# One of eight token tiles sums its states through ScalarE and a PSUM heap, with a new schedule of the side stages

## The chip, the cores and the metric

The kernel runs on 8 cores of one Trainium2 chip. The batch of 8 sequences is split so that each core computes one sequence of 1024 tokens; the cores run the same program and exchange nothing. The metric is the time on the device, in microseconds (us), of the slowest of the eight cores. The time before is the median of 3 runs, 358.01 us (357.45 to 358.66).

## The reference, cut to what matters

A block of a Mamba layer with a feed-forward net, and a mixture of eight experts beside it, both added to the input. Each sequence has 1024 tokens of 256 channels; the inner width DI is 512 and each inner channel keeps 16 states.

```python
xs, z = split(xn @ in_proj_w.T)             # 512 + 512 channels
xs = silu(causal_conv4(xs) + conv_b)
dt_r, Bm, Cm = split(xs @ x_proj_w.T)        # 16 + 16 + 16
dt = softplus(dt_r @ dt_proj_w.T + dt_proj_b)
def step(h, inp):                            # h: 512 channels x 16 states
    h = exp(dt_t * A) * h + dt_t * B_t * xs_t
    return h, sum over n of h[:, n] * C_t[n]
y = (scan(step) + D * xs) * silu(z)
h = layernorm(y @ out_proj_w.T + xn)
f = layernorm(leaky(h @ ffn_w1.T + b1) @ ffn_w2.T + b2 + h)
moe = sum over 8 experts of gate_e * (gelu(xn @ w1_e + b1_e) @ w2_e + b2_e)   # top 2 gates
out = x + f + moe
```

The change touches the sum over n (the 16 states) and the gate silu(z).

## The kernel before, in words

**Pieces and tiles.** A core's 1024 tokens are 8 tiles of 128 (tile 0 to 7), in three pieces: tiles 0 and 1, tiles 2 to 5, tiles 6 and 7. For each piece the recurrence runs state by state (16) and channel block by channel block (4 blocks of 128 channels on the partitions, tokens along the free axis): 64 scans of 256, 512 and 256 tokens, 192 in all. A scan's number is called its slot: the first piece has slots 0 to 63, the second 64 to 127, the last 128 to 191.

**One scan and the sum behind it.** ScalarE makes the decay `dA` of a scan (line 1118, five scans ahead in the first and last piece, three in the second). GpSimd (POOL in the profile) makes the input term `bu` (line 1381, one product of 1024 columns at a time, at most three ahead). VectorE (DVE) scans (line 905). When the four blocks of a state are scanned, TensorE (PE) turns each tile of it, four 128x128 transposes into a PSUM buffer `hT` (`turn`, line 588; two buffers). VectorE then adds the turned tile times the column of C for that state to the running sum `y` (`add_up`, line 918): one sum for each state and tile, 128 in all, 32 of them in the last piece. `y` begins as the skip term D * xs (turned by `skip`, line 625, and copied out by ScalarE, line 1250), is multiplied by the gate at the end (GpSimd, line 1468; for the last two tiles VectorE, line 1044), turned back (`turn_y`, line 720), copied by ScalarE to `yT` (`keep_y`, line 1271), and goes into the output projection (`project_out`, line 725).

**Side stages.** Beside the scans every engine has streams of other work: `pre` (input projection, convolution taps, dt, B and C for the next piece), `side` and `post` (gate projection z, then for the piece just scanned: output projection, layer norms, the two feed-forward layers), and `moe` (routing, gates, first expert layer, GELU, multiplication by the gates on GpSimd, second expert layer). The experts work on halves of 512 tokens; the second half's second layer (`pe_m2`, line 885) runs in the last piece, and so do the output projection and the feed-forward net of the second piece. What is left for the last two tiles after the last scan is the stream `late`.

**What sets the order.** Each engine's program is written out in one order. The table `SLOT` gives each side step a due time in slots, and `weave` puts the steps between the scans:

```python
def go(self):
    self.due = max(self.due, next(self.pieces, NEVER))
...
for slot in range(FIRST, BEHIND + STEPS):
    main(slot)
    while min(st.due for st in streams) < slot + 1:
        min(streams, key=lambda st: st.due).go()
```

So a step with due time 46.1 stands behind all main work of slot 46 and ahead of that of slot 47; a due time smaller than that of the step before it in the same stream counts as that one's. Slots are places in the queues, not times: engines run ahead of each other as far as the semaphores let them, and a step whose semaphore is not there yet holds everything behind it on its engine. All transfers are issued by SyncE (SP) in such an order too.

## Time and profile before

| | |
|---|---|
| median of 3 runs | 358.01 us (357.45 to 358.66) |
| the profiled execution's own time | 360.2 us |
| its span on the slowest core (core 5) | 358.4 us |
| spans of the eight cores | 345.3 to 358.4 us |
| mean granted TensorE clock of the cores | 0.822 (core 5) to 0.895 (core 7) |
| first scan of core 5 starts | 32.2 us |
| second piece: its first scan starts | 125.1 us |
| last piece: first scan starts, last scan starts | 259.1 us, 332.7 us |

The profile shows one execution on core 5. A granted clock of 1.00 is TensorE at 2.4 GHz and 0.50 is 1.2 GHz; means between them mix stretches at different clocks. PE is TensorE's matmuls, PEld its weight loads, DVE VectorE, ACT ScalarE, POOL GpSimd. A single-precision matmul that is no transpose shows as two matmul records, a transpose as one. In a timeline the number in brackets is the idle time ahead of the instruction and what ended it. Start times of an engine's neighbouring instructions give its pitch; single durations overlap by some 0.1 us.

### The profile page before, as it was taken

The page shows a single profiled execution, that of the slowest core. Times are in us where ns is not written, and L with a number is a line of the kernel's source. Part 1 is how long each engine was busy: PE and PEld are TensorE (multiplying, and loading weights), DVE is VectorE, ACT ScalarE, POOL GpSimd, SP SyncE. Part 2 cuts the span into 40 slices and gives each one's busy share as a digit, 9 for nine tenths or more (in the row PEclk, how much of TensorE's full clock was granted, in tenths as well). Part 3 has the DMA queues.
Part 4 walks back from the last instruction along what each step waited for, and adds up shares of the span by engine and source line. Part 5 has one row for each costly group of instructions (what it writes and reads, how often), then busy time and mean ns, then how long its engine had stood idle before and what let it go on. Part 6 is the DMA issues. An engine that isn't in the chain of part 4 may idle for free.

```text
span 358.4 us, 4004 instructions; the slowest of 8 cores (345.3 to 358.4 us)
## 1 busy us (share of the span) xinstructions
PE 293.8 (82%) x1254; PEld 204.6 (57%) x1254; DVE 288.3 (80%) x458; ACT 203.5 (57%) x367; POOL 226.6 (63%) x195
## 2 busy tenths in 40 slices
PE   4859899988969959989989788856589499998775
PEld 3644354443545647867877644433367376787564
DVE  2574996866876688699899989999996899998623
ACT  1486658888698344258774435647744465544121
POOL 3238543059976769488296959676889785553311
PEclk9998886877877765888877979985569789999899
DMA  6915682010014650000311102101562110000100
GB/s 144 231 51 132 143 236 75 30 35 0 15 42 109 117 88 30 29 2 0 91 45 44 30 31 47 41 32 59 100 78 65 53 60 30 0 2 0 59 2 29
DMA packets 15765, 21.56 MB, mean 60 GB/s; under 512 B 2616, under 2 KB 10336, under 8 KB 15488
## 3 DMA queue, kind: packets, MB, share of 16 engines
q1 hardware_dynamic: 15744, 21.31, 24.1%
q8 instruction: 10, 0.16, 0.2%
q14 instruction: 11, 0.09, 0.1%
HBM read 20.16 MB, written 1.15 MB: 59 GB/s over the span
## 4 chain that ended last, share of the span: by engine, by line
PE 40%; DVE 25%; ACT 16%; issue 10%; POOL 5%; DMA 2%; SPq 1%; DVEq 0%; POOLq 0%; ACTq 0%
DVE hrows L905 14%; DVE y L918 8%; PE hT L588 6%; PE side_ps L714 5%; PE moe_ps L864 4%; PE side_ps L725 4%; PE pre_ps L606 3%; POOL bu L1381 3%; PE moe_ps L885 3%; PE side_ps L742 2%; ACT dA L1118 2%; DMA bconv_s<-in_bconv 2%; ACT hid L1364 2%; POOL hid L1539 1%; PE side_ps L720 1%
## 5 line engine op out<-in xcount | busy, mean ns | idle before, releaser
L1381 POOL TENSOR_TENSOR bu<-xs,bbc 128x1024 f32<-128x1024 f32 (+2 forms) x66 | 151.1, 2297 | 31.4 <-DVE hrows L905 23.8
L1118 ACT ACTIVATE dA<-dt,nega 128x256 f32<-128x256 f32 (+1 forms) x180 | 92.6, 544 | 59.8 <-DVE hrows L905 59.4
L905 DVE TENSOR_TENSOR_SCAN hrows<-dA,carry,bu 128x256 f32<-128x256 f32 (+1 forms) x124 | 120.7, 993 | 0.8 <-POOL bu L1381 0.8
L588 PE MATMUL hT<-ident,hrows 128*128 128x128 f32 x512 | 93.6, 327 | 29.3 <-DVE y L918 14.5
L918 DVE SCALAR_TENSOR_TENSOR y<-hT,cT,y 128x512 f32<-128x512 f32 x128 | 93.3, 730 | 23.0 <-PE hT L588 22.9
L588 PEld LDWEIGHTS hT<-ident,hrows 128*128 128x128 f32 x512 | 72.4, 167 | 63.3 <-DVE hrows L905 25.2
L905 DVE TENSOR_TENSOR_SCAN hrows<-dA,bu 128x256 f32<-128x256 f32 x56 | 36.1, 676 | 13.2 <-ACT dA L1118 10.7
L864 PE MATMUL moe_ps<-xnT,m_s 128*128 128x512 f32 x64 | 36.8, 704 | 3.5 <-ACT hid L1352 2.3
L885 PE MATMUL moe_ps<-m_s,hid 128*128 128x256 f32 x128 | 33.6, 413 | 0.0
L885 PEld LDWEIGHTS moe_ps<-m_s,hid 128*128 128x128 f32 x128 | 26.4, 210 | 4.1
L1539 POOL TENSOR_TENSOR hid<-hid,grow 128x512 f32<-128x512 f32 x16 | 21.0, 1327 | 11.5 <-DMA grow<-g_rows 10.5
L864 PEld LDWEIGHTS moe_ps<-xnT,m_s 128*128 128x128 f32 x64 | 12.8, 221 | 15.9 <-issue 10.8
L714 PE MATMUL side_ps<-win_s,xnT 128*128 128x512 f32 x32 | 20.9, 791 | 0.3 <-ACT gz L1278 0.2
L1352 ACT ACTIVATE hid<-moe_ps,mb_s 128x512 f32<-128x512 f32 x16 | 10.9, 681 | 13.9 <-PE moe_ps L864 13.9
L606 PE MATMUL pre_ps<-xnT,win_s 128*128 128x256 f32 (+1 forms) x28 | 12.3, 593 | 4.3 <-DMA bconv_s<-in_bconv 1.9
L1389 POOL COPY carry<-hrows 128x4 f32<-128x4 f32 x32 | 6.2, 193 | 14.5 <-DVE hrows L905 14.5
L725 PE MATMUL side_ps<-wout_s,yT 128*128 128x256 f32 x48 | 13.8, 439 | 1.4 <-ACT yT L1271 1.4
L1489 POOL TENSOR_TENSOR post_rs<-post_ve,mhalf 128x1 f32<-128x1 f32 x4 | 2.2, 554 | 18.2 <-DVE post_ve L1038 18.2
L742 PE MATMUL side_ps<-h1T,f_s 128*128 128x256 f32 (+1 forms) x32 | 12.3, 521 | 0.8 <-ACT h1T L1301 0.4
L957 DVE SCALAR_TENSOR_TENSOR pre_ps<-xpad,wconv_s,pre_ps 128x256 f32<-128x256 f32 (+1 forms) x14 | 7.9, 563 | 5.9 <-ACT pre_ps L1142 5.6
L750 PE MATMUL side_ps<-f_s,yT 128*128 128x256 f32 x48 | 12.1, 399 | 0.0
L725 PEld LDWEIGHTS side_ps<-wout_s,yT 128*128 128x128 f32 x48 | 10.1, 221 | 3.5 <-ACT yT L1271 2.1
(213 smaller groups left out, 384.8 us busy)
## 6 DMA issues: line engine op xcount, KB each, us to landing
bbc<-b_rows SPq DMA_DIRECT2D x31, 256.0 KB, 3.8
grow<-g_rows SPq DMA_DIRECT2D x16, 256.0 KB, 3.8
m_s<-in_m SPq DMA_DIRECT2D x2, 1024.0 KB, 11.7
win_s<-in_win SPq DMA_DIRECT2D x2, 512.0 KB, 7.7
f_s<-in_f SPq DMA_DIRECT2D x2, 512.0 KB, 13.1
xres<-in_x SPq DMA_DIRECT2D x1, 1024.0 KB, 13.7
out_y<-h SPq DMA_DIRECT2D x3, 256.0 KB, 2.2
xn<-in_x SPq DMA_DIRECT2D x2, 256.0 KB, 5.8
```

The source lines that it names most:

```text
L588: t = pe.transpose(hT[i % NHT][:, g * P:(g + 1) * P], hrows[:, (q * G + g) % (GROUPS * G), at:at + P], ident[:, :])
L606: t = pe.matmul(bank[:, i * W[k]:(i + 1) * W[k]], win_s[:, kk, g * P:(g + 1) * P], xnT[:, kk, tokens(k)], start=(kk == 0), stop=(kk == K - 1))
L714: t = pe.matmul(side_ps[:, :], xnT[:, kk, j * P:(j + 1) * P], win_s[:, kk, DI:2 * DI], start=(kk == 0), stop=(kk == K - 1))
L725: pe.matmul(bank[:, n * DM:(n + 1) * DM], yT[:, g, j % J * P:(j % J + 1) * P], wout_s[:, g, :], start=(g == 0), stop=False)
L742: t = pe.matmul(bank[:, i * W[k]:(i + 1) * W[k]], f1_s[:, kk, m * P:(m + 1) * P], h1T[:, kk, h_held(k)], start=(kk == 0), stop=(kk == K - 1))
L864: t = pe.matmul(moe_ps[:, :], m1_s[:, ex, kk, :], xnT[:, kk, m * T:(m + 1) * T], start=(kk == 0), stop=(kk == K - 1))
L885: t = pe.matmul(bank, hid[:, ex, n * P:(n + 1) * P], m2_s[:, ex, :], start=False, stop=(ex == E - 1))
L905: dve.tensor_tensor_scan(hrows[:, s % (GROUPS * G), 0:W[k]], dA_tile(s), bu_tile(i)[:, r, :], carry[:, n, g:g + 1] if k else 0.0, ALU.mult ...
L918: dve.scalar_tensor_tensor(out=y[:, j % RING, :], in0=hT[i % NHT][:, :], scalar=cT[:, j, n:n + 1], in1=y[:, j % RING, :], op0=ALU.mult, op ...
L1118: act.activation(dA_tile(s), dt[:, g, held(k)], ACT.Exp, scale=nega[:, g, n:n + 1]).then_inc(s_dA, 1)
L1381: pool.tensor_tensor(bu_tile(i), xs[:, blk, held(k)], b_row(q).unsqueeze(1).to_broadcast([P, n, W[k]]), ALU.mult).then_inc(s_bu, 1)
L1539: pool.tensor_tensor(hid[:, ex, :], hid[:, ex, :], grow[i % 2][:, :], ALU.mult).then_inc(s_mg, 1)
```

## The change

Tile 6, the first of the last piece, no longer sums on VectorE. For each state ScalarE multiplies the turned tile by the column of C into an SBUF buffer (`scale`, due one slot behind the turn), and TensorE turns that back with four transposes that accumulate into one PSUM bank, the heap (`turn_back`, due six slots behind the turn; the bank is `pre_ps`). The heap is begun by the skip term, now a plain product with the identity, issued behind `turn_c` at slot 129. At the end VectorE multiplies the heap by the gate straight into `yT` (`direct`); the gate of tile 6 is therefore projected channel-first (16 records of 128 columns instead of 4 of 512). For tile 6 the copy out of the skip, `turn_y` and `keep_y` fall away. The number of `add_up` on VectorE falls from 128 to 112.

The whole of `SLOT` is new as well. The entries that the prediction speaks of, and the new code:

```diff
 SLOT = {
...
-    "pe_turn_x": ((-19.48, 2.47), (45.61,)),
+    "pe_turn_x": ((-58.36, -55.13), (55.93,)),
...
-    "pe_skip": ((38.47, 45.96, 47, 50.49), (88.5, 89.42)),
-    "pe_turn_c": ((34.05,), (94.51,)),
-    "pe_z": ((-1, 6.01, 6.03, 11.08, 52.01, 56.01, 58.52, 60.51),),
+    "pe_skip": ((40.05, 45.18, 10.12, -6.37), (94.44, 129.36)),
+    "pe_turn_c": ((47.06,), (107.78,)),
+    "pe_z": ((-15.9, 3.01, 6.5, -8.93, 55.9, 59.52, 44.83, 62.38),),
...
-    "pe_m2": ((73, 71.05, 75.01, 79.51, 83.03, 91.53, 93.54, 97.55), (150, 160, 169.98, 175.01, 186.5, 184.04, 175.04, 190.51)),
+    "pe_m2": ((72.01, 73.04, 75.55, 78.49, 83.16, 91.63, 92.25, 96.77), (150.99, 157.94, 171.94, 178.99, 189.6, 191.13, 133.6, 147.54)),
-    "act_turn_x": ((-14.1, -6.5), (54.01,)),
+    "act_turn_x": ((-34, -0.81), (48.98,)),
...
-    "act_dt": ((25.5, 27.48, 34.53, 36.51), (85.05, 87.04)),
-    "act_soft": ((29.01, 38.5), (88.51,)),
+    "act_dt": ((27.67, 32.68, 37.34, 39.33), (66.72, 93.84)),
+    "act_soft": ((-0.4, 18.6), (14.14,)),
...
-    "act_norm2": ((96.01,), (189, 194.49)),
+    "act_norm2": ((101.17,), (110.75, 143.05)),
...
-    "pool_soft": ((30.98, 40.49), (96.43,)),
-    "dve_cT": ((48.11,), (95.98,)),
+    "pool_soft": ((38.63, 24.48), (99.48,)),
+    "dve_cT": ((50.46,), (123.39,)),
...
-    "dve_top": ((27.52,), (103.6,)),
-    "dve_sum": ((36.98,), (104.53,)),
+    "dve_top": ((22.7,), (103.69,)),
+    "dve_sum": ((46.1,), (111.5,)),
...
-    "pool_u": ((38.52, 48.5), (98.44,)),
+    "pool_u": ((44.06, 26.86), (46.92,)),
...
-    "pool_mask": ((32.99,), (65.01,)),
+    "pool_mask": ((46.15,), (109.9,)),
...
-    "sp_rest": ((-7.99, -5.92, -5, -2.53, 2.5, 8.49, 14.53, 15.53, 17.54, 15.05),),
-    "sp_b": ((42.47,), (76.98,)),
+    "sp_rest": ((-46.02, -50.97, -50.52, -32.92, -1.47, 30.04, 3.01, -22.46, -16.48, -32.02),),
+    "sp_b": ((22.87,), (118.97,)),
...
+    "scale": ((1.51,),),
+    "back": ((6.94,),),
 }
...
+    DIRECT = (6,)
...
+        scaled = [y[:, 0, :], sb("scaled1", [P, DI])[:, :]]
+        heap = {6: pre_ps}
...
             def turn(i):
                 q, j = TURNS[i]
                 w.wait_ge(s_scan, G * (q + 1))
-                w.wait_ge(s_sum, i - NHT + 1)
+                if i - NHT in SUMS:
+                    w.wait_ge(s_sum, SUMS.index(i - NHT) + 1)
+                elif i - NHT in BACKS:
+                    w.wait_ge(s_scaled, BACKS.index(i - NHT) + 1)
...
+            def turn_back(i):
+                q, j = TURNS[i]
+                b = BACKS.index(i)
+                w.wait_ge(s_scaled, b + 1)
+                for g in range(G):
+                    t = pe.matmul(heap[j][:, g * P:(g + 1) * P], scaled[b % 2][:, g * P:(g + 1) * P], ident[:, :],
+                                  start=False, stop=(q % DS == DS - 1 and g == G - 1), is_transpose=True)
+                t.then_inc(s_back, 1)
...
             def late():
                 yield BEHIND
-                for n, j in enumerate(TILES[LAST]):
-                    w.wait_ge(s_lyz, n + 1)
-                    turn_y(j, dA[n])
+                w.wait_ge(s_lyz, 1)
+                turn_y(NJ - 1, dA[1])
...
+            def direct(j):
+                w.wait_ge(s_szm, (1, NM)[piece_of(j) == LAST])
+                w.wait_ge(s_back, backed(j))
+                w.wait_ge(s_f2mm, EDGES[piece_of(j)] // 2)
+                w.wait_ge(s_skip, EDGES[min(piece_of(j) + 2, NP)])
+                dve.tensor_tensor(yT[:, :, j % J * P:(j % J + 1) * P], heap[j][:, :].rearrange("p (g t) -> p g t", g=G),
+                                  gz[:, j, :].rearrange("p (g t) -> p g t", g=G), ALU.mult).then_inc(s_yTd, 1)
...
+            def scale(i):
+                q, j = TURNS[i]
+                b = BACKS.index(i)
+                w.wait_ge(s_hT, i + 1)
+                w.wait_ge(s_cT, q // DS + 1)
+                w.wait_ge(s_back, b - 1)
+                act.activation(scaled[b % 2], hT[i % NHT][:, :], ACT.Copy, scale=cT[:, j, q % DS:q % DS + 1]).then_inc(s_scaled, 1)
```

## Rows read from the trace of the kernel before

**Rows 1.** The page's part 1: busy us, share of the span, instructions.

```profile
PE 293.8 (82%) x1254; PEld 204.6 (57%) x1254; DVE 288.3 (80%) x458; ACT 203.5 (57%) x367; POOL 226.6 (63%) x195
```

**Rows 2.** Busy time by stretch, the three pieces: us, PE, PEld, DVE, ACT, POOL, PEclk.

```profile
36.40:124.50 88.10, 78.11 (x267) 43.48 (x268) 66.51 (x117) 66.11 (x116) 54.28 (x45) 0.77 0.31 80
...
125.00:259.00 134.00, 108.74 (x473) 79.79 (x471) 124.81 (x153) 75.18 (x115) 99.36 (x78) 0.76 0.18 44
259.00:336.00 77.00, 65.62 (x336) 51.38 (x336) 70.85 (x121) 37.68 (x82) 53.96 (x37) 0.91 0.17 39
```

**Rows 3.** Busy time by stretch inside the last piece, same columns as rows 2.

```profile
259.00:268.00 9.00, 7.52 (x32) 5.74 (x33) 9.00 (x15) 3.38 (x9) 7.90 (x7) 0.62 0.66 91
268.00:278.00 10.00, 9.12 (x54) 7.64 (x53) 6.44 (x12) 4.92 (x11) 9.64 (x6) 1.00 0.24 64
278.00:288.40 10.40, 5.52 (x31) 4.24 (x29) 9.35 (x20) 6.08 (x13) 8.68 (x9) 0.73 0.18 62
288.40:300.00 11.60, 10.82 (x52) 7.88 (x52) 10.98 (x17) 7.71 (x16) 8.64 (x4) 0.95 0.16 50
300.00:312.00 12.00, 11.14 (x56) 7.85 (x55) 12.00 (x20) 6.35 (x14) 6.85 (x4) 1.00 0.00 1
312.00:324.00 12.00, 10.76 (x66) 9.23 (x63) 12.00 (x20) 5.40 (x13) 5.71 (x3) 1.00 0.01 1
324.00:333.40 9.40, 9.40 (x50) 7.98 (x48) 8.48 (x19) 3.84 (x8) 4.88 (x7) 1.00 0.00 0
```

**Rows 4.** Timeline of DVE, last piece: start, us, line, operation.

```profile
302.68 0.72 DVE L918 SCALAR_TENSOR_TENSOR y<-hT,cT,y 128x512 f32<-128x512 f32 x1
303.32 1.38 DVE L905 TENSOR_TENSOR_SCAN hrows<-dA,carry,bu 128x256 f32<-128x256 f32 x2
304.62 0.72 DVE L918 SCALAR_TENSOR_TENSOR y<-hT,cT,y 128x512 f32<-128x512 f32 x1
```

**Rows 5.** Timeline of PE, last piece: a pair of turns and what follows.

```profile
311.73 1.04 PE L588 MATMUL hT<-ident,hrows 128*128 128x128 f32 x8
312.60 1.89 PE L750 MATMUL side_ps<-f_s,yT 128*128 128x256 f32 x8
```

**Rows 6.** Groups by line and form: busy us, mean ns, idle before.

```profile
L1226 ACT ACTIVATE yT<-xs,d_s 128x512 f32<-128x512 f32 x4 | 2.7, 714 | 0.0
L1250 ACT ACTIVATE y<-pre_ps 128x512 f32<-128x512 f32 x6 | 3.5, 587 | 1.2 <-PE pre_ps L625 1.2
L1381 POOL TENSOR_TENSOR bu<-xs,bbc 128x1024 f32<-128x1024 f32 x63 | 148.5, 2363 | 31.4 <-DVE hrows L905 23.8 <-DMA bbc<-b_rows 7.6
L1447 POOL TENSOR_TENSOR xs<-xs,dt 128x1024 f32<-128x1024 f32 x3 | 7.1, 2364 | 0.0
```

**Rows 7.** Timeline of DVE, first piece: scans and copies with the waits ahead of them.

```profile
32.24 2.43 DVE L905 TENSOR_TENSOR_SCAN hrows<-dA,bu 128x256 f32<-128x256 f32 x4 [4.22 <-ACT dA L1118]
...
67.73 1.27 DVE L905 TENSOR_TENSOR_SCAN hrows<-dA,bu 128x256 f32<-128x256 f32 x2 [0.74 <-ACT dA L1118]
...
74.48 1.27 DVE L905 TENSOR_TENSOR_SCAN hrows<-dA,bu 128x256 f32<-128x256 f32 x2 [2.51 <-POOL bu L1381]
...
85.30 0.69 DVE L905 TENSOR_TENSOR_SCAN hrows<-dA,bu 128x256 f32<-128x256 f32 x1 [2.51 <-ACT dA L1118]
...
101.85 0.23 DVE L999 COPY cT<-pre_ps 128x64 f32<-128x64 f32 x1 [2.03 <-PE pre_ps L635]
```

**Rows 8.** Timeline of PE and DVE behind the last scan.

```profile
333.43 1.30 PE L588 MATMUL hT<-ident,hrows 128*128 128x128 f32 x8
...
335.85 1.28 DVE L1044 TENSOR_TENSOR y<-y,gz 128x512 f32<-128x512 f32 x2
...
337.93 3.42 PE L725 MATMUL dA<-wout_s,yT 128*128 128x256 f32 x8
...
341.41 1.89 PE L725 MATMUL pre_ps<-wout_s,yT 128*128 128x256 f32 x8
```

**Rows 9.** Busy time of a stretch in which TensorE only turns; columns as rows 2.

```profile
240.00:259.00 19.00, 11.10 (x40) 7.15 (x40) 19.00 (x21) 13.34 (x18) 14.54 (x10) 0.50 0.33 69
```

More of the change, by code:

```diff
@@ L204, in build_block, with heaped @@
     XD = (0, 0, T // 2)
+    DIRECT = (6,)
+    def heaped(j):
+        return sum(i not in DIRECT for i in range(j + 1))
+    SKIPS = [j for k in range(NP) for j in sorted(TILES[k], key=lambda j: (k == LAST and j in DIRECT, j))]
     b_dram = nc.dram_tensor("b_rows", [DS, L], F32).ap()
@@ L320, in build_block @@
         s_bu, s_dA, s_scan, s_carry, s_hT, s_sum = (sem(n) for n in ("bu", "dA", "scan", "carry", "hT", "sum"))
+        s_scaled, s_back, s_yTd = (sem(n) for n in ("scaled", "back", "yTd"))
         (s_prest, s_preve, s_prers, s_xn, s_tr, s_xnT, s_inp, s_xpad, s_tap, s_conv, s_pconv, s_xs, s_xd, s_xpmm, s_brows,
@@ L345, in turned, with backed @@
             return sum(len(TILES[i // DS]) for i in range(q + 1))
+        SUMS = [i for i, (_, j) in enumerate(TURNS) if j not in DIRECT]
+        BACKS = [i for i, (_, j) in enumerate(TURNS) if j in DIRECT]
+        SCALE_AT = {slot + int(SLOT["scale"][0][0]): i for slot, i in TURN_AT.items() if i in BACKS}
+        BACK_AT = {slot + int(SLOT["back"][0][0]): i for slot, i in TURN_AT.items() if i in BACKS}
         def summed(j):
-            return TURNS.index(((piece_of(j) + 1) * DS - 1, j)) + 1
+            return SUMS.index(TURNS.index(((piece_of(j) + 1) * DS - 1, j))) + 1
+        def backed(j):
+            return BACKS.index(TURNS.index(((piece_of(j) + 1) * DS - 1, j))) + 1
         SOFT = (((0,), (1,), tuple(range(2, G))), *(tuple(tuple(range(i, i + 2 * T // W[k])) for i in range(0, G, 2 * T // W[k]))
@@ L363, in build_block @@
         BU = [(q, g, n) for q in range(NQ) for g, n in products(q)]
-        def bu_of(s):
-            q, g = divmod(s, G)
-            return next((i, g - g0) for i, (at, g0, n) in enumerate(BU) if at == q and g0 <= g < g0 + n)
-        BU_OF = [bu_of(s) for s in range(TOTAL)]
+        BU_OF = [(i, r) for i, (_, _, n) in enumerate(BU) for r in range(n)]
         def bu_upto(q):
@@ L436, in meets @@
                 return other == at_bank and (s not in OWN or lo < at + W[s // STEPS] and at < lo + W[o // STEPS])
-            return max((o for o in range(first) if meets(o)), default=-1)
+            return next((o for o in reversed(range(first)) if meets(o)), -1)
         DA_BEFORE = [dA_before(s) for s in range(TOTAL)]
@@ L594, in main @@
                     turn(TURN_AT[slot])
+                if slot in BACK_AT:
+                    turn_back(BACK_AT[slot])
             def turn_x(k, kks, bank):
@@ L705, in pre @@
                     yield SLOT["pe_turn_c"][k - 1][0]
-                    w.wait_ge(s_yin, EDGES[k + 1])
+                    w.wait_ge(s_yin, heaped(EDGES[k + 1] - 1))
                     turn_c(k, pre_ps)
+                    for j in TILES[k]:
+                        if j in DIRECT:
+                            yield next(at)
+                            w.wait_ge(s_cT, k + 1)
+                            skip(k, j, heap[j])
             def project_z(j):
@@ L1126, in main @@
                     made[0] += 1
+                if slot in SCALE_AT:
+                    scale(SCALE_AT[slot])
             def window(at):
@@ L1322, in late @@
                 yield BEHIND
-                for n, j in enumerate(TILES[LAST]):
-                    keep_y(j, dA[n])
+                keep_y(NJ - 1, dA[1])
                 for n, j in enumerate(TILES[LAST]):
@@ L1463, in post @@
                 for k in range(LAST):
-                    for j, at in zip(TILES[k], SLOT["pool_yz"][k]):
+                    for j, at in zip([j for j in TILES[k] if j not in DIRECT], SLOT["pool_yz"][k]):
                         yield at
```

157 lines of the change are left out of this document (88 added, 69 removed).

## The prediction

> **What bounds the kernel now.** I read the page's busy shares first: PE and DVE are both busy for four fifths of the span, ACT and POOL less [rows 1]. Such a share averages over three pieces with different limits, so the windows come next [rows 2]. In the first piece DVE works 66.5 of 88.1 us: neither engine is full, and DVE's timeline shows single waits, each with the engine that ended it [rows 7]. In the second piece DVE works 124.8 of 134 us and sets the pace. In the last piece DVE works 70.9 of 77 us and PE 65.6; this is where the change takes sums away. Cut finer [rows 3], that piece has two parts. From 288.4 to 333.4 us (slots 150 to 191) DVE is busy 10.98 + 12.00 + 12.00 + 8.48 = 43.5 of 45.0 us, and PE 10.82 + 11.14 + 10.76 + 9.40 = 42.1: both are full. From 259.0 to 288.4 (slots 128 to 149) DVE works 24.8 and PE 22.2 of 29.4 us; most of PE's pause is in the third stretch (5.5 of 10.4 us), where the layer norm of the second piece has to come through before there is more side work, and its granted clock falls to 0.73.
>
> **What a sum costs on each engine.** On DVE a sum starts at 302.68, a pair of scans at 303.32, the next sum at 304.62 [rows 4]: 0.64 us for a sum, 1.30 for two scans. A state of the last piece is four scans and two sums, 3.88 us; with one sum 3.24. Sixteen sums less are 10.2 us of DVE. On PE eight transposes start at 311.73 and the next work at 312.60 [rows 5]: 0.87 us at granted clock 1.00, so four cost 0.435, and the sixteen turn-backs 7.0 us. The skip of tile 6, now plain products, shows as eight records of 128 columns, 0.87 us at that pitch, and it now stands inside the last piece; its gate projection has the same number of columns as before and counts nothing. ACT's scaling is not in the trace; a copy out of PSUM takes 0.59 us and one with a scale per partition 0.71 [rows 6]. I take 0.71, the row with the scale: 16 x 0.71 = 11.4 us on an engine that has 39 of 77 us free in this piece [rows 2]. It stands behind the decay of five scans ahead, and the next turn of tile 6 is four slots later, so I cost its latency at nothing as long as ACT isn't held up by a copy for a side stage. Where it is, PE's next turn waits too, a path that the sum on DVE did not have.
>
> **Last piece, term F.** In slots 150 to 191 there are 10.5 turn-backs: PE 42.1 + 10.5 x 0.435 = 46.7 us, DVE 43.5 - 10.5 x 0.64 = 36.8. The bound passes from DVE to PE, and the part gets longer, 45.0 to 46.7. In slots 128 to 149 DVE loses five sums (3.2 us), while PE gets three turn-backs and the skip, 2.2 us, of which its pause holds all. I take -3.5 there: the pause shrinks as DVE comes faster to the norm. Together -1.8. Bounds: DVE stays the bound and all is gained, -10.2; PE does 7.9 us more and keeps all its pauses, +7.9. I stay near zero because both engines are full in the longer part. The four half tiles of the experts' second layer now stand together ahead of the last turns (pe_m2, 189.6 to 191.13); as PE is behind by then, they cost what they cost wherever they stand. ACT's last norm calls (now all at 188.82) stand ahead of the last two scalings and wait for POOL's root; those half tiles on PE cover that.
>
> **Behind the last scan, term G.** Before, PE's last turns start at 333.43 and the output projection at 337.93 [rows 8]: two sums, two gates (1.28 us), two turns and two copies in a row. Then the first tile's projection takes 3.42 us where the second takes 1.89. After it, one sum and one gate are on that path; tile 6 waits for one scaling, one turn-back and one product on DVE, and no copy. Worked out by these durations its projection starts some 3.3 us behind the last turns, not 4.5: -1.2. If the pause is short enough that it also runs at the higher clock, 1.5 more. I take -1.8, bounds -2.7 and 0.
>
> **The new schedule, first piece.** Five steps matter.
> A: the first scan waits 4.22 us for a decay [rows 7], because ACT takes the copy of the second turned x first (act_turn_x at -6.5) and PE makes it behind a projection. Now PE turns x early and ACT copies at -0.81, behind five decays. But POOL's first products and the taps behind keep their pace, so I take -0.5; bounds 0 and -4.2.
> B: at slot 28 DVE waits 2.51 us for POOL, which sat waiting for the routing maximum, due on DVE at 27.52; now it is due at 22.7. At slot 36 it waits 2.51 us for a decay: ACT was held by POOL's addition for dt. At slot 24 it waits 0.74 us for ACT's SiLU window, now one copy shorter. Of these 5.8 us I take -4.0, as a removed wait uncovers the next engine (PE is 89% busy here); bounds 0 and -5.8.
> C: a new wait. DVE's sum over the gates, due at 46.1, needs POOL's masking at 46.15, and that now stands behind three long products (pool_u, pool_soft) that moved to 44.06. From the end of scan 35 POOL has six products of 2.36 us (the first addition, two bu, those three) and two short copies, 14.9 us, until the mask; DVE needs 11 scans and five sums, 9.8. Everything behind it on DVE, the scans included, stands 5.1 us. In return the wait for C's transpose (2.03) goes, as PE and ACT catch up meanwhile, and so do some of PE's short ones. I take +1.0; bounds -3.0 and +5.1.
> D: z of the second half moves from slot 52 to 55.9 on PE, which bunches it with the third piece's input projection: between +2 and -2, taken as 0.
> E: SP. Five weight loads go from slots 8 to 18 to slot 30, behind the B rows of piece two, whose wait for ACT's copy holds the queue as before; first used at slot 62, they are covered. The B rows of piece three go from slot 77 to 119, so the loads of bbc behind them no longer stand; DVE never waited for those, so 0. The gates' write at 43.95 holds the loads of states 15 and 16 until ACT's copy at slot 47; POOL needs them at slot 56, so 0. Second piece: nothing of weight moves, 0, between +2 and -3.
>
> **The sum.** -1.8 (F) - 1.8 (G) - 0.5 (A) - 4.0 (B) + 1.0 (C) = -7.1. The profiled execution took 360.2 us, 1.8 of them outside its span; it lies 2.2 above the median of the runs shown. I set the sum against its own time, 353.1, and carry the difference to the median: 358.0 - 7.1 = 351.
>
> **The rivals.**
> 1. Slower: the clock. PE's 65.6 us in the last piece ran at a mean granted 0.91, 59.7 us at full clock; with 7.9 more, 67.6. If steadier work gets it a granted 0.81, they take 83.5 us, with four of pauses 87.5 against 77: F is +10.5, and with the other terms (-5.3) the time is 363. It decides below a granted 0.87, where F reaches +5.3 (67.6 / 0.87 + 4 = 82). For it: the first two pieces run at 0.77 and 0.76. Against: where PE is densest in the last piece, it is granted 1.00 [rows 3].
> 2. The turn-backs don't hold the clock. From 240 to 259 us PE only turns, is busy 11.1 of 19 us, and is granted 0.50, the level of 1.2 GHz [rows 9]. If the added transposes run at that level, four cost 0.87 and F is +5.2: 358. Against: the turns between matmuls ran at 1.00 [rows 5]. The Trainium skill states as a rule, in TensorE: Matmul & The Clock Gate, Part 4: PE-mode transpose, that work in transpose mode doesn't lift the clock to the full rate; by that rule this rival is the time, and the change adds just such work. Rows 9 agree with it, but PE also paused there, so they can't tell the kind of work from its amount.
> 3. DVE stays the bound, PE finding room in its pauses: F about -9, the time 344. Against: the 42.1 of 45.0 us.
> 4. The schedule gives nothing: B's waits come back elsewhere (-1.0) and C costs 4: 357. For it: three engines pass work in a ring here, and the first piece is where each waits for the other. That the change does less than it says lies here too: a tile whose sum waits on ACT's queue behind side copies.
>
> **How the numbers follow.** Forecast 0.50, rival 1 0.13, rival 2 0.12, rival 3 0.10, rival 4 0.15. A measurement of this kernel tells about 0.3%, 1.1 us, from no change. Faster: 0.50 + 0.10 + 0.08 of rival 4 + 0.04 of rival 2 = 0.72; same: 0.04 of each of the two = 0.08; slower: the rest, 0.20. The range goes from rival 3's 344 up past rivals 2 and 4, to 360, and leaves out most of rival 1 and the far end of 3. Forecast alone: 346 to 356.
>
> **What would show it.** Right: in the last piece PE over 90% busy and DVE under 85%, sums on DVE 112; turn-backs near 0.44 us for four at clock 1.00; no wait of DVE at slots 28 and 36, one of 3 to 5 us ahead of the gates' sum with POOL as its releaser; from the last turns to the output projection 3.3 us. Wrong: the last piece under 70 us (rival 3) or over 79 (rival 1), turn-backs at 0.87 (rival 2), or a first piece as long as before (rival 4).

## The result, and the profile after

The changed kernel takes 342.75 us, the median of 4 runs (342.47 to 345.97), against 358.34 for the kernel before beside it: ratio 0.959, interval 0.952 to 0.967, some 15.6 us less. The forecast was 351 with a range of 344 to 360. The direction was right, and the gain is twice the one forecast: the measured time lies below the range, near the 344 of rival 3, though not for that rival's reason, as the stretches show. The times given below are medians of all executions of a kernel; of the kernel before the profiled execution (360.2 us) was one of the slower ones, so its stretches are compared on several cores, and at a like granted clock where that matters.

The profiled execution took 342.47 us; its span on core 5 is 340.7. The page's part 1 answers to [rows 1]:

```profile
PE 288.5 (85%) x1330; PEld 205.8 (60%) x1330; DVE 276.6 (81%) x442; ACT 210.2 (62%) x381; POOL 228.7 (67%) x195
```

PE shows 76 more matmul records and is busy 5.3 us less: a record of a turn took 313 ns on the mean instead of 327, at a mean granted clock of 0.854 instead of 0.822. DVE lost 11.7 us. The next view is the busy time by stretch, for the first piece (less its rim), the second, and the last up to the last turns; it answers to [rows 2].

```profile
30.00:118.00 88.00, 78.56 (x283) 43.48 (x281) 69.20 (x119) 67.71 (x120) 59.14 (x48) 0.79 0.42 85
118.00:244.00 126.00, 104.83 (x481) 77.07 (x481) 123.26 (x155) 74.82 (x114) 99.50 (x77) 0.79 0.23 49
245.90:318.40 72.50, 67.55 (x393) 56.83 (x394) 59.02 (x101) 45.13 (x96) 53.02 (x37) 0.96 0.23 39
```

The second window runs 1.9 us ahead of the second piece. In the piece itself, 119.9 to 245.9 us, DVE does nearly the same work as before (123.1 us, before 124.8), but the piece is 126 us long instead of 134: of DVE's 9.2 us of waits 2.9 are left. That is the row the forecast got wrong. Cut finer, the last piece answers to [rows 3]:

```profile
266.00:274.10 8.10, 5.20 (x43) 4.35 (x42) 8.06 (x20) 6.68 (x15) 7.59 (x8) 1.00 0.43 70
274.10:285.00 10.90, 10.90 (x58) 7.95 (x57) 9.85 (x16) 8.46 (x18) 10.90 (x5) 1.00 0.25 50
285.00:295.00 10.00, 10.00 (x60) 7.68 (x59) 10.00 (x17) 9.02 (x20) 7.18 (x4) 1.00 0.11 27
295.00:305.00 10.00, 10.00 (x67) 9.13 (x66) 8.50 (x14) 6.85 (x16) 5.01 (x3) 1.00 0.00 0
305.00:312.70 7.70, 7.70 (x51) 6.99 (x50) 7.23 (x17) 2.39 (x5) 1.57 (x4) 1.00 0.01 2
312.70:318.40 5.70, 5.70 (x30) 4.98 (x28) 1.38 (x3) 2.65 (x5) 3.51 (x4) 1.00 0.00 0
```

From slot 150 (274.1) to the last turns (318.4) PE has no gap, at granted clock 1.00. Ahead of it, in the stretch where PE was idle for 4.9 of 10.4 us before, at granted clock 0.73, it is now idle for 2.9 of 8.1 us, at 1.00.

The same stretches, read from the starts of the scans in DVE's timeline (us; the last column is the granted clock of slots 24 to 64):

| core | to first scan | 0-24 | 24-64 | 64-80 | 80-128 | 128-150 | 150-191 | behind 191 | clock |
|---|---|---|---|---|---|---|---|---|---|
| before, 5 | 32.2 | 35.5 | 57.4 | 37.8 | 96.2 | 29.8 | 43.8 | 25.8 | 0.76 |
| before, 0 | 31.3 | 35.5 | 52.7 | 36.4 | 95.7 | 32.0 | 45.7 | 27.2 | 0.93 |
| before, 7 | 29.1 | 35.5 | 52.7 | 35.8 | 93.1 | 29.8 | 43.6 | 25.7 | 0.92 |
| after, 5 | 30.0 | 37.9 | 52.0 | 31.2 | 94.9 | 28.2 | 38.6 | 28.0 | 0.81 |
| after, 0 | 29.2 | 38.0 | 52.0 | 31.8 | 94.7 | 27.5 | 38.6 | 28.0 | 0.79 |

On core 5 that is -2.2, +2.4, -5.4, -6.6, -1.3, -1.6, -5.2, +2.2: together -17.7, the difference of the spans. Cores differ by the clock that they are granted. Before, cores 4 and 5 were granted 0.76 in slots 24 to 64 and the other six 0.92 or 0.93; in the execution after, all eight were granted 0.78 to 0.81. Core 5 was the last in before with a low clock in its first two pieces; its last piece was one of the shortest. Slots 64 to 80 are shorter by 3.9 to 6.6 us on every core.

### The profile page after: what moved, and what is told of

It is laid out like the page before. It is cut to its first block and busy times, and to the rows that moved or that the text cites. A ratio compares the mean times of both kernels' runs of the same rounds, so it can differ in the third digit from the quotient of the medians.

```text
span 340.7 us, 4155 instructions; the slowest of 8 cores (338.2 to 340.7 us)
## 1 busy us (share of the span) xinstructions
PE 288.5 (85%) x1330; PEld 205.8 (60%) x1330; DVE 276.6 (81%) x442; ACT 210.2 (62%) x381; POOL 228.7 (67%) x195
## 5 line engine op out<-in xcount | busy, mean ns | idle before, releaser
L611 PE MATMUL hT<-ident,hrows 128*128 128x128 f32 x512 | 88.0, 313 | 23.8 <-DVE y L974 18.2
L611 PEld LDWEIGHTS hT<-ident,hrows 128*128 128x128 f32 x512 | 69.3, 160 | 53.4 <-DVE y L974 21.0
L974 DVE SCALAR_TENSOR_TENSOR y<-hT,cT,y 128x512 f32<-128x512 f32 x112 | 81.8, 730 | 14.5 <-PE hT L611 14.4
L1616 POOL TENSOR_TENSOR hid<-hid,grow 128x512 f32<-128x512 f32 x16 | 21.1, 1326 | 11.8 <-DMA grow<-g_rows 10.6
L941 PEld LDWEIGHTS moe_ps<-m_s,hid 128*128 128x128 f32 x128 | 25.8, 206 | 3.7
L765 PE MATMUL side_ps<-win_s,xnT 128*128 128x512 f32 x28 | 17.2, 748 | 1.7 <-ACT gz L1356 1.7
L776 PE MATMUL side_ps<-wout_s,yT 128*128 128x256 f32 x48 | 12.3, 402 | 0.2 <-ACT yT L1349 0.2
L765 PEld LDWEIGHTS side_ps<-win_s,xnT 128*128 128x128 f32 x28 | 5.8, 225 | 8.0 <-issue 4.9
```

Source lines behind the costliest of these rows:

```text
L611: t = pe.transpose(hT[i % NHT][:, g * P:(g + 1) * P], hrows[:, (q * G + g) % (GROUPS * G), at:at + P], ident[:, :])
L765: t = pe.matmul(side_ps[:, :], xnT[:, kk, j * P:(j + 1) * P], win_s[:, kk, DI:2 * DI], start=(kk == 0), stop=(kk == K - 1))
L776: pe.matmul(bank[:, n * DM:(n + 1) * DM], yT[:, g, j % J * P:(j % J + 1) * P], wout_s[:, g, :], start=(g == 0), stop=False)
L941: t = pe.matmul(bank, hid[:, ex, n * P:(n + 1) * P], m2_s[:, ex, :], start=False, stop=(ex == E - 1))
L974: dve.scalar_tensor_tensor(out=y[:, j % RING, :], in0=hT[i % NHT][:, :], scalar=cT[:, j, n:n + 1], in1=y[:, j % RING, :], op0=ALU.mult, op ...
L1616: pool.tensor_tensor(hid[:, ex, :], hid[:, ex, :], grow[i % 2][:, :], ALU.mult).then_inc(s_mg, 1)
```

## The experiments

**What each part brings.** Four kernels take the change apart: the new sum alone, the new schedule alone, and each with only the first two pieces' entries of the schedule new.

```diff
 new sum alone:        code of the change, SLOT of before (skip of tile 6 at 129.36)
 schedule alone:       code of before, SLOT of the change (both skips at 94.44)
 first two pieces:     as schedule alone, but pe_turn_y[1], pe_out[1], pe_f1[1], pe_f2[1],
                       pe_m2[1] and the other entries of the last piece as before
 sum and first two:    code of the change, those entries of the last piece as before
```

> The changed sum of tile 6 (scaling, turn-backs, gate product) with the schedule of the kernel before; only the skip of tile 6 stands at slot 129.36 as in the change. Theory S (the schedule of the first two pieces brought most): the first two pieces stay as before (first scan of slot 128 near 259 us on a core at the low clock), the last piece ends on PE with all eight half tiles of the experts still ahead of the last turns, and the time is 354 to 360, ratio 0.99 to 1.005. Theory D (the sum taken off VectorE brought most): 346 to 350, ratio 0.965 to 0.98.

Measured 358.66 us (353.67 to 359.9) beside 358.84 for before (352.8 to 361.17): no change that these executions show. Theory S.

> The kernel before with the new schedule and all sums still on VectorE; the skips of both last tiles stand at 94.44. Theory S: slots 0 to 127 take what they take in the changed kernel (first scan of slot 128 near 246 us instead of 259), the last piece is bound by VectorE as before (74 to 77 us), time 344 to 349, ratio 0.96 to 0.975. Theory D: the schedule is there to serve the new sum and alone gives little, 354 to 358, ratio 0.99 to 1.0.

Measured 354.41. Slots 0 to 127 behave as S says (first scan of slot 128 at 243.2 to 246.2 us), but the time is D's: the last piece got longer. From the last scan to the end it takes 31.5 to 33.1 us instead of 25.7 to 27.2. DVE's timeline on core 4, behind the last scan, and PE's in front of the turns that it waits for:

```profile
327.10 0.75 DVE L918 SCALAR_TENSOR_TENSOR y<-hT,cT,y 128x512 f32<-128x512 f32 x1 [5.30 <-PE hT L588]
```

```profile
320.85 1.89 PE L885 MATMUL moe_ps<-m_s,hid 128*128 128x256 f32 x8
...
323.01 3.62 PE L885 MATMUL moe_ps<-m_s,hid 128*128 128x256 f32 x16
326.46 1.04 PE L588 MATMUL hT<-ident,hrows 128*128 128x128 f32 x8
```

This is the bunch of half tiles ahead of the last turns. With all sums on DVE, PE had room for them under DVE's work (on this core it is busy for 38.6 of 43.9 us in slots 150 to 191), and behind the last scan they cost in full.

> The kernel before with the new schedule for everything that belongs to the first two pieces; the side stages of the last piece (output projection, norms and feed-forward net of the second piece, second layer of the second expert half) keep their old due times, and all sums stay on VectorE. Theory S: slots 0 to 127 as in the run with the whole schedule, the last piece 77 us as before, time 345 to 350, ratio 0.965 to 0.98; within 1 us of the whole schedule alone. Theory D: 354 to 358. If the whole schedule alone is faster than this one by over 1.5 us, the new places of the last piece's stages count for themselves.

Measured 349.33: S, and 5.1 us faster than the whole schedule alone, so without the sum that they were laid out for, the new places of the last piece's stages cost some 5 us.

> The fourth cell of the table: new schedule in the first two pieces, the changed sum of tile 6, and the old due times for the side stages of the last piece. The same without the changed sum took 349.33, the whole change 342.75. Theory W (the sum and the new places of the last piece's stages need each other: the sum alone gave nothing with the old schedule, the new places alone cost 5): 346 to 349. Theory U (the parts add up, the sum is worth some 7 us once the first pieces are in order): 341.5 to 344.5.

Measured 348.53: W. The interval of its ratio to the kernel before is 0.969 to 0.983, that of the change 0.952 to 0.967. The table of medians (the kernel before has 358 to 359 beside each of them):

| | old places, old sum | new places, old sum | old places, new sum | new places, new sum |
|---|---|---|---|---|
| first two pieces old | 358.8 | not run | 358.66 | not run |
| first two pieces new | 349.33 | 354.41 | 348.53 | 342.75 |

The first two pieces' schedule brings 9.5 us. The sum brings 0.8 in the old places, which is within the scatter of the executions, and 11.7 in the new ones. DVE's timeline of the last piece in the run with the sum and the old places (core 4) shows where part of its saved work goes:

```profile
258.47 0.75 DVE L974 SCALAR_TENSOR_TENSOR y<-hT,cT,y 128x512 f32<-128x512 f32 x1 [4.28 <-PE hT L611]
...
267.73 0.75 DVE L1073 BATCH_NORM_STATS2 post_st<-h 128x6 f32<-128x256 f32 x2 [3.34 <-ACT h L1370]
...
303.96 0.75 DVE L1073 BATCH_NORM_STATS2 post_st<-h 128x6 f32<-128x256 f32 x2 [1.60 <-ACT h L1396]
```

The old due times are slots, and with a sum less per state DVE comes to a slot sooner; the residual sums that its norm statistics need still come at PE's and ACT's pace. So DVE stands at statistics that were once on time (in the kernel before the longest wait for them on this core is 0.16 us). In the change they are due at 142.46 and 186.91 instead of 137.53 and 176.98, and neither wait is there. This is a part of the 5.8 us between the two kernels: up to the last scan DVE waits 5.3 us at statistics on this core and 7.6 us for turns, the first line shown among them; in the change on the same core it waits 3.4 us for turns, 4.0 for a decay and nothing at statistics. The eight half tiles stand at their old places in this run as well, which has a price of its own (below).

**The second piece.** In the kernel before, DVE's timeline of slots 64 to 80 on core 5 shows these waits, which the prediction did not look at (the first stands just ahead of the scan of slot 64, which starts at 125.14):

```profile
124.47 0.75 DVE L918 SCALAR_TENSOR_TENSOR y<-hT,cT,y 128x512 f32<-128x512 f32 x1 [1.19 <-PE hT L588]
...
128.74 0.75 DVE L918 SCALAR_TENSOR_TENSOR y<-hT,cT,y 128x512 f32<-128x512 f32 x1 [1.15 <-PE hT L588]
...
137.86 1.28 DVE L905 TENSOR_TENSOR_SCAN hrows<-dA,carry,bu 128x512 f32<-128x512 f32 x1 [0.75 <-POOL bu L1381]
...
146.00 0.75 DVE L918 SCALAR_TENSOR_TENSOR y<-hT,cT,y 128x512 f32<-128x512 f32 x1 [3.19 <-PE hT L588]
```

PE's timeline there shows the second block of the third piece's input projection ahead of a turn, and PE then waiting for the scans that it had itself held up. Behind this wait the first block of the output projection takes 3.78 us, where its second takes 2.28, and the turn behind both is the one that DVE waits 3.19 us for:

```profile
124.22 3.62 PE L606 MATMUL pre_ps<-xnT,win_s 128*128 128x256 f32 x8
127.64 1.84 PE L588 MATMUL hT<-ident,hrows 128*128 128x128 f32 x8
133.51 1.97 PE L588 MATMUL hT<-ident,hrows 128*128 128x128 f32 x8 [4.03 <-DVE hrows L905]
...
138.89 3.78 PE L725 MATMUL side_ps<-wout_s,yT 128*128 128x256 f32 x8
...
145.26 1.22 PE L588 MATMUL hT<-ident,hrows 128*128 128x128 f32 x8
```

After, the block stands behind one more turn, and PE waits 1.05:

```profile
119.89 1.09 PE L611 MATMUL hT<-ident,hrows 128*128 128x128 f32 x4
120.77 3.02 PE L641 MATMUL pre_ps<-xnT,win_s 128*128 128x256 f32 x8
123.62 0.70 PE L611 MATMUL hT<-ident,hrows 128*128 128x128 f32 x4
125.38 1.39 PE L611 MATMUL hT<-ident,hrows 128*128 128x128 f32 x8 [1.05 <-DVE hrows L961]
```

Five runs move this block's three links (PE's projection, ACT's copy, DVE's six taps) in the kernel before, and back in the changed one.

```diff
-    "pe_in": (..., (59.52, 63.95)),
+    "pe_in": (..., (59.52, 65.74)),                 # link 1
-    "act_in": (..., (61.53, 63.56)),
+    "act_in": (..., (61.53, 65.97)),                # link 2
-    "dve_tap": (..., (..., 65.51, 72.54, 65.54, 66.55, 68.57, 69.53)),
+    "dve_tap": (..., (..., 69.05, 65.12, 43.06, 72.55, 50.86, 79.95)),   # link 3
```

> The kernel before with one entry of the schedule changed: the second block of the third piece's input projection (eight matmuls on PE, 3.6 us) goes from slot 63.95 to 65.74, behind one more turn. Theory P (the second piece was long since VectorE waited for turns that stood behind this block): the waits for PE at slots 64 to 72 (1.19, 1.15 and 3.19 us before) fall below 1 us together and the time goes down by 3 to 5 us, ratio 0.985 to 0.992. Rival R (the waits come from PE's general lag, made up of many entries, and from its clock): 0 to -1 us, ratio 0.997 to 1.0.

Link 1 alone: 358.89 beside 358.84. The rival's time, but not its reason. On core 4 the waits for PE's turns have almost gone, as theory P said, and another has come:

```profile
122.83 0.49 DVE L957 SCALAR_TENSOR_TENSOR pre_ps<-xpad,wconv_s,pre_ps 128x256 f32<-128x256 f32 x1 [1.87 <-ACT pre_ps L1142]
...
136.53 0.75 DVE L918 SCALAR_TENSOR_TENSOR y<-hT,cT,y 128x512 f32<-128x512 f32 x1 [0.25 <-PE hT L588]
```

The taps, at their old place, now wait for a block that comes later. On the mean of the eight cores slots 64 to 80 take 36.4 us, before 36.3.

> The kernel before with the whole second block of the third piece's convolution moved, not PE's projection alone: projection 63.95 to 65.74, ScalarE's copy 63.56 to 65.97, VectorE's six taps from 65.54-72.54 to 69.05-79.95, as the change has them. Theory K (one chain, PE to ScalarE to VectorE, stood in the way of the turns at slots 64 to 80, and moving PE's link alone passed the wait on to the taps): slots 64 to 80 fall from about 36 to 31.5 to 33 us on every core, and the time by 3 to 5 us, ratio 0.985 to 0.992. Rival R (the waits belong to PE's lag as a whole, from the gate projections and the bias fold ahead): slots 64 to 80 stay at 35 to 37 us, ratio 0.997 to 1.0.

All three links: 352.52 beside 358.12, 5.6 us less. By the times alone this is unclear (the interval of the ratio is 0.979 to 1.005); the stretches tell more. Slots 64 to 80 take 31.2 to 34.2 us on the eight cores, against 35.8 to 37.8, and the whole second piece 125.3 to 128.2, against 128.8 to 133.9. Theory K, though not on every core down to the 31.2 to 31.8 of the change.

> The kernel before with VectorE's six taps of the second block alone moved later (65.54-72.54 to 69.05-79.95), PE's projection at 63.95 and ScalarE's copy at 63.56 as before. The waits of slots 64 to 80 in the kernel before are 4 to 6 us (PE's turns 2.2 to 5.5, ScalarE's copy 0.1 to 0.5, POOL's product 0.8). Theory T (the taps on VectorE were what held it): slots 64 to 80 at 31.5 to 33.5 us, time -4 to -6. Theory L (PE's link is needed too): the waits for turns stay, slots 64 to 80 at 35 to 37, time within 1 us.

> The kernel before with PE's projection of the second block (63.95 to 65.74) and VectorE's taps (to 69.05-79.95) moved, ScalarE's copy left at 63.56. Theory L (PE and VectorE links together do it): slots 64 to 80 at 31.5 to 34 us as with all three moved. Rival S (the copy left early on ScalarE now waits for the later projection and holds the decays behind it): 34.5 to 37 us, with a wait of VectorE for a decay behind slot 64.

Link 3 alone: 355.77 (349.82 to 357.46) beside 359.1, slots 64 to 80 at 32.8 to 34.9. On the mean of the cores that is 2.2 us less than before, where all three links gave 3.2; but the granted clock there was 0.82 to 0.95 too, and 0.69 to 0.83 before. Links 1 and 3 without ACT's copy: 358.06, 34.4 to 35.9, with a wait of DVE for a decay of 1.45 us on core 3: rival S, the copy now holds the decays queued behind it. So it is the chain. Of the two links that were moved alone DVE's does more; ACT's was not moved alone.

> The changed kernel with the second block of the third piece's convolution put back (projection 65.74 to 63.95, ScalarE's copy 65.97 to 63.56, six taps of VectorE to 65.54-72.54), the reverse of the run that moved the chain in the kernel before and gave 5.6. Theory K (this chain stands in the way of the turns): slots 64 to 80 go from 31.2-31.8 back to 34-36 us on every core, the time up by 3 to 5, to 346 to 348. Rival R (the rest of the new schedule took PE's lag away, so the chain no longer matters): under 1 us, 342 to 344.

All three links put back in the changed kernel: 349.07, 6.3 us more (interval of the ratio to the kernel before 0.968 to 0.985, of the change 0.952 to 0.967), slots 64 to 80 at 35.6 to 37.2 on every core and each stretch behind them within 0.7 us of what it was on the mean of the cores. The whole second piece takes 130.6 to 132.7 us, after 125.3 to 126.6: as long as in the kernel before. DVE's waits on core 0:

```profile
124.74 0.75 DVE L974 SCALAR_TENSOR_TENSOR y<-hT,cT,y 128x512 f32<-128x512 f32 x1 [2.65 <-PE hT L611]
...
134.31 1.28 DVE L961 TENSOR_TENSOR_SCAN hrows<-dA,carry,bu 128x512 f32<-128x512 f32 x1 [2.13 <-ACT dA L1183]
```

Eight numbers of the table of due times carry 6 of the 15.6 us.

**PE in the last piece.**

```diff
 fewer:                for g in range(1):                # in turn_back, instead of G
 twice:                for n, g in enumerate(2 * list(range(G))):
 old half tiles:       pe_m2[1] = (150, 160, 169.98, 175.01, 186.5, 184.04, 175.04, 190.51)
```

> The changed kernel with every turn-back of tile 6 issued twice (its sum over states counts each state twice). PE gets 64 more transposes, 7.0 us at 0.109 each, 4.6 of them in slots 150 to 191 and 0.4 behind the last turns. Theory PE: slots 150 to 191 grow from 38.6 to about 43 us and the time by 5 to 7 us, to 347.5 to 350. Rival V: PE still has room, the time grows by under 2 us. Rival clock (transposes lower the granted clock): the granted clock of slots 150 to 191 falls below 1.00 and the time grows by over 8 us.

Measured 349.48, 6.7 more than the change: theory PE. On cores 2 and 3, whose granted clock was down to 0.75 in slots 128 to 149 already, slots 150 to 191 take 45.3 and 45.5 us at 0.93; on the other six they take 42.2 or 42.3 at 1.00, on core 5 with no gap on PE:

```profile
266.20:308.40 42.20, 42.20 (x266) 35.73 (x265) 36.30 (x61) 26.83 (x57) 24.63 (x14) 1.00 0.09 17
```

> The changed kernel with one of the four transposes in each turn-back of tile 6 left out three times (only channel block 0 is added up; blocks 1 to 3 of tile 6 keep only the skip term). PE loses 48 transposes at 0.109 us, 5.2 us, of which 3.4 lie in slots 150 to 191. Theory PE (PE sets the pace of slots 150 to 191): they fall from 38.6 to about 36 us, where VectorE (35.6 busy) becomes the bound, and the time by 3 to 4.5 us, to 338.5 to 340. Rival V (VectorE and the ring of waits set it already): under 1 us, 342 to 343.

Measured 343.71: no gain. The kernel leaves out three of the four transposes of every turn-back. Neither theory: PE has small gaps, the granted clock of slots 150 to 191 is 0.95 to 0.98 on six cores instead of 1.00, and they take 38.7 to 40.2 us; on cores 2 and 3, again down to 0.75 in slots 128 to 149, it is 0.89 and they take 41.1. On core 5:

```profile
265.00:303.70 38.70, 37.40 (x202) 29.95 (x201) 35.73 (x61) 27.82 (x60) 24.75 (x14) 0.97 0.10 21
```

> The changed kernel with the second expert half's second layer at its old due times (150 to 190.51 instead of four half tiles at 189.6 to 191.13). Theory N (with the new sum PE is full from slot 150 on, so a half tile costs the same ahead of the last scan and behind it): slots 150 to 191 get about 5 us longer (38.6 to 43 or 44), the stretch from the last scan to the last turns as much shorter (5.7 to about 1), the time stays within 1.5 us, ratio to the kernel before 0.955 to 0.963. Rival M (the bunch keeps the scans fed and brought part of the gain): 345.5 to 349, ratio 0.964 to 0.975, as the half tiles push turns back and VectorE waits.

Measured 345.19, between the theories (interval 0.951 to 0.980, which by itself does not tell it from the change). Slots 150 to 191 get 2.4 us longer (41.0 to 41.2), and the rest behind the last scan (27.3 to 29.2) is shorter by 0.7 at most. So the bunch behind the last scan is worth some 2 us with the new sum. Spread, PE has gaps of 0.6 us in slots 150 to 191; the runs don't say why it needs the rest longer for the same work.

**First piece.**

```diff
 mask first:           pool_mask[0] 46.15 -> 44.0, pool_gate[0] 14.32 -> 46.2
 old turned x:         pe_turn_x[0] = (-19.48, 2.47), act_turn_x[0] = (-14.1, -6.5)
```

> The changed kernel with POOL's masking of the gates due at 44.0 instead of 46.15, ahead of the long products that moved to 44.06, and the gates' product at 46.2. The prediction's step C put VectorE's wait for it at 5.1 us; the trace of the changed kernel shows 1.90. Theory C (VectorE's queue stands for this wait): the wait goes and slots 24 to 64 get 1 to 2 us shorter, time 340.5 to 342. Rival (PE's turns or a decay are late next): slots 24 to 64 within 0.5 us, 342 to 343.5.

> The changed kernel with the old due times of the second piece's turned x (PE -19.48 and 2.47, ScalarE's copies -14.1 and -6.5), the heart of the prediction's step A. Theory A (early turns free ScalarE for the first decays, gain 0.5 to 2.2): the first scan starts about 2 us later and the time is 343 to 345. Rival A0 (what the first scan gains, the next 24 slots give back, since POOL and the taps keep their pace): the first scan later, slots 0 to 24 shorter by the same, 342 to 343.5.

Measured 344.47 and 343.21, neither to be told from the change by its time. With the mask first, slots 24 to 64 take 52.0 on all cores, as in the change. The wait for POOL is gone, and on core 6 the next sum waits 2.56 us for PE's turn, where it waited 0.55 in the change: the rival. With the old turned x, the first scan comes at 29.3 to 31.7 instead of 27.9 to 30.0 and slots 0 to 24 take 35.9 to 37.8 instead of 37.8 to 38.8: A0. The early turns move time from one stretch to the next.

**Is there more?** ACT's first residual copy of the last piece waits 3.27 us for PE in the changed kernel, with four decays behind it, and DVE waits for these.

```diff
 both copies later:    act_res1[1] (133.56, 140.45) -> (135.95, 142.47), dve_stat1[1] 142.46 -> 143.1
 first copy later:     act_res1[1] (133.56, 140.45) -> (135.95, 140.45)
 norm forward:         act_res1[1] -> (135.95, 141.2), dve_stat1[1] -> 141.9, act_norm1[1] -> (143.5, 144.9),
                       pool_rs1[1] -> 141.95
```

> The changed kernel with one wait of the last piece taken out: ScalarE's first residual copy of the last piece goes from 133.56 to 135.95 and the second from 140.45 to 142.47 (with it VectorE's first norm statistics from 142.46 to 143.1). In the trace of the changed kernel ScalarE waits 3.27 us at this copy for the output projection, with four decays queued behind it, and VectorE then waits 1.53 + 4.04 us. Theory Q (the queue behind the copy causes it): slots 128 to 150 go from 27.8 to 24-26 us and the time by 1.5 to 3.5, to 339 to 341. Rival (the second output projection on PE then comes later and the layer norm with it): within 1 us of the change.

Measured 346.28 beside 359.1 (ratio 0.9655, 0.961 to 0.970; the change 0.959, 0.952 to 0.967): the time is 3.5 us above the change's, and on every core slots 128 to 191 are longer by 3.6 to 4.9 us. Slot 138 comes 4 us sooner, at 257.7 on core 0, and all of it is lost by slot 150. On core 0, first ACT's norm call, which waits for POOL, with a scaling queued behind it; then PE's next turn, which needs the buffer that this scaling reads; then the busy time by stretch:

```profile
271.28 1.09 ACT L1341 ACTIVATE h<-h,post_mr,post_rs 128x256 f32<-128x256 f32 x2 [2.45 <-POOL post_mr L1537]
```

```profile
273.49 1.94 PE L611 MATMUL hT<-ident,hrows 128*128 128x128 f32 x8 [4.65 <-ACT scaled L1192]
```

```profile
270.00:275.00 5.00, 1.51 (x7) 1.54 (x8) 3.97 (x8) 3.72 (x8) 4.92 (x5) 0.74 0.22 49
275.00:280.00 5.00, 5.00 (x20) 4.47 (x19) 4.64 (x8) 2.64 (x6) 5.00 (x3) 0.58 0.19 38
```

The changed kernel in the first of these stretches, also core 0:

```profile
270.00:275.00 5.00, 3.38 (x24) 3.14 (x25) 5.00 (x9) 5.00 (x13) 5.00 (x3) 1.00 0.21 64
```

PE stands 4.65 us, its granted clock falls, and slots 150 to 191 take 41.1 to 41.5 us instead of 38.6. This is the path that the prediction named when it costed the scaling (PE's next turn waits when ACT is held); in the changed kernel PE's longest such wait is 1.65 us on this core.

> The changed kernel with the first residual copy of the last piece alone moved (133.56 to 135.95); the second and the norm statistics stay. Theory N (what cost 3.5 us in the run that moved both was the later norm: its call held a scaling on ScalarE, PE paused 4.65 us and its granted clock fell to 0.50 for 6.9 us): here the wait of 4.04 us shrinks to under 2, no such pause comes, the granted clock of slots 150 to 191 stays at 1.00 on most cores and the time is 339 to 342. Rival (any wait taken out ahead of the norm only lets PE run into the pause): 345 to 347, with the granted clock of slots 150 to 191 below 0.97.

> As the run that moved both copies, but with the norm pulled forward: copies at 135.95 and 141.2, VectorE's statistics at 141.9, ScalarE's norm calls at 143.5 and 144.9, POOL's root at 141.95. Theory N: the scaling is held for a shorter time, PE's pause ahead of the next turn is under 2 us, slots 150 to 191 stay at 38.6 to 39.5 us, time 339 to 342. Rival: the norm calls wait as long for POOL's root wherever they stand, the pause and the fall of the clock remain, 344.5 to 347.

Measured 343.31 (ratio 0.956, 0.951 to 0.961) and 348.51 (0.9705). With the first copy alone moved, the clock holds and slots 128 to 150 stay at 27.1 to 28.0: other waits take the place of the one removed, and the time can't be told from that of the change. With the norm forward the time is above the rival's range too. PE's pause for the scaling is 2.39 us on core 0, instead of 4.65, but DVE now stands 3.36 us at the norm statistics for ACT's second copy, and on six cores slots 150 to 191 take 41.0 or 41.1 us at a granted 0.96 or 0.97. None of the versions run is measurably faster than the change.

## Why the prediction was wrong

**The step that failed is E with its second piece: "nothing of weight moves, 0, between +2 and -3".** It measured -8.0 on core 5 (134.0 to 126.0, and -6.6 of it in slots 64 to 80), and is three quarters of the 10.6 us by which the sum missed on the profiled core. On the other seven cores it is -3.1 to -5.6, beyond the bound of -3 on every one. The prediction read [rows 2] as "DVE works 124.8 of 134 us and sets the pace" and stopped there. Of the other 9.2 us 5.3 were waits in slots 64 to 80, and the entries of one convolution block, which moved by some two slots on PE and ACT and by up to seven on DVE, stood right in front of them. That this chain carries the second piece is shown in both directions: moved in the kernel before it takes the piece from 130.9 to 126.9 us on the mean of the cores, put back in the change from 126.1 to 132.0. Of the times, 5.6 and 6.3 us, only the second is clear of the noise. The rest on core 5, 1.6 us in slots 80 to 96, is not settled: before there were three short waits for turns (0.52, 0.95 and 0.45 us), after one of 0.70. The granted clock has a part, as cores of before that were granted 0.90 to 0.95 there took 30.9 to 32.6 us; but core 4, granted 0.81, took 33.4, and core 5 of the change at 0.81 takes 31.9.

**F was right in its sum on core 5 and wrong inside; that the sum came out is luck.** Forecast -1.8 from slot 128 to the last turns, measured 74.4 to 72.5, -1.9, on core 5. In parts: slots 128 to 149 gave -1.6 for the -3.5 taken, and from slot 150 to the last turns it went from 44.5 to 44.3, where 45.0 to 46.7 was forecast: two errors of 1.9 us that cancel. PE did become the bound, but 46.7 added the turn-backs to 42.1 us of busy time. After, ten turn-backs stand in that stretch, and without their 4.4 us it takes 39.9; so the 42.1 were more than the work needed at clock 1.00. The granted clock of 0.95 in their first part [rows 3] accounts for some 0.5 of the 2.2 us; the rest stays open. (In slots 128 to 149 the 5.5 us that the prediction names for PE's third stretch are its busy time; the pause was 4.9.) That the four half tiles "cost what they cost wherever they stand" did not hold either: with the new sum they are cheaper behind the last scan by some 2 us. (With the old sum, where PE is not behind, the schedule with the bunch took 5 us more.) And the term was read on core 5 alone: on core 0 the same stretch went from 78.6 to 71.8.

**G** was forecast at -1.8 with a bound of -2.7, and measured -2.7 on core 5: from the last turns to the projection 3.3 us, as worked out (318.37 to 321.65), and the higher clock behind it as well. The first projection block takes 1.99 us instead of 3.42 [rows 8]. PE's timeline of the changed kernel:

```profile
288.90 0.60 PE L621 MATMUL pre_ps<-ident,scaled 128*128 128x128 f32 x4
289.34 1.88 PE L793 MATMUL side_ps<-h1T,f_s 128*128 128x512 f32 x4
...
318.37 1.04 PE L611 MATMUL hT<-ident,hrows 128*128 128x128 f32 x8
...
321.65 1.99 PE L776 MATMUL dA<-wout_s,yT 128*128 128x256 f32 x8
```

The first two lines are a turn-back and what follows: 0.44 us for four, as forecast. The scaling takes 0.68 us where 0.71 was taken.

**A, B and C** were taken at -0.5 - 4.0 + 1.0 = -3.5 and measured -5.2 on core 5 up to slot 64, which went from 125.1 to 119.9. A is -2.2 at the first scan and is given back by slot 24; the run with the old turns shows the same trade. B's three waits at slots 24, 28 and 36 [rows 7] are gone; others stand there now, of 3.07 us for a turn and of 2.09 and 2.94 us for decays. C's wait is there, in front of the gates' sum and ended by POOL, but 1.90 us long and not 5.1, since DVE came to it later, held by a turn:

```profile
85.06 0.75 DVE L974 SCALAR_TENSOR_TENSOR y<-hT,cT,y 128x512 f32<-128x512 f32 x1 [3.07 <-PE hT L611]
...
94.15 0.19 DVE L1157 TENSOR_REDUCE gsum<-gex 128x4 f32<-128x32 f32 x1 [1.90 <-POOL gex L1604]
```

Part of this term is the clock: on the six cores that were granted 0.92 or 0.93 in slots 24 to 64 before, slot 64 came 117.3 to 120.9 us into the span and now comes at 118.4 to 119.4. Nearer to a like clock slots 24 to 64 are shorter: they went from 57.2 and 57.4 us at 0.76 (cores 4 and 5) to 52.0 at 0.78 to 0.81. In the run with the half tiles spread, where the first two pieces are the change's, they took 49.3 to 50.2 at 0.95 to 0.99, and slot 64 came at 112.5 to 117.1, against 52.7 at 0.92 or 0.93 before.

**The rivals.** Rival 1 (a lower clock in the last piece) went the other way: 1.00 on all cores from slot 150 to 191, against 0.92 to 0.99. (By its own figures F reaches 4.7 and not 5.3 at a granted 0.87; nothing hangs on that.) Rival 2 is refuted by the 0.44 us and by the run that issues the turn-backs twice and keeps 1.00 on six of eight cores. The Trainium skill (TensorE: Matmul & The Clock Gate, Part 4: PE-mode transpose) states that work in transpose mode doesn't lift the clock to the full rate. The trace doesn't agree where transposes stand among matmuls with no gap: on core 2, 136 of the 230 records of slots 150 to 191 are transposes, at 1.00. No run here has transposes alone with no gap. Rival 3's time came true and its reason did not: DVE is not the bound in slots 150 to 191 (35.6 of 38.6 us busy, PE 38.6). Rival 4 is refuted by the run with the schedule of the first two pieces alone, 9.5 us, and, as more than half of that is the second piece's, by slots 24 to 64 near a like clock.

## What to carry to other kernels

An engine that is busy 93% of a piece still has waits, and more than half of them can sit in one place, as here: list them before calling a piece bound, and ask of every entry that moves near them, however little, which queue it leaves. A chain over several queues is best moved whole: moving PE's link alone only changed the name of the wait, and DVE's alone gave a part. When due times are counted in the bound engine's own steps, taking work off that engine makes every other deadline earlier, so the new sum and a new layout can each be worth nothing alone and much together.

## What the runs showed of the hardware that was not expected

Less work on PE bought no time where it opened gaps: without 48 of the transposes slots 150 to 191 ran at a granted 0.95 to 0.98 on six cores and took 38.7 to 40.2 us, with all of them at 1.00 and 38.6 or 38.7. One pause of 4.65 us was followed by a fall of the granted clock (0.74 and 0.58 in the two stretches shown), and the gain of 4 us ahead of it turned into a loss of 3.5. And the granted clock of the first two pieces differs between cores of one execution, by pairs (in slots 24 to 64 of before 0.76 on cores 4 and 5 and 0.92 or 0.93 on the other six, with 57.2 and 57.4 us against 52.7), so that the slowest core can be the slowest for its clock, and its other stretches need not be typical.
